# Values and sums of exponentials of one attention unit, side by side in one half of a slot

## What was changed

A new function `joined(b, s)` says for each slot whether the mix and the sums stand together in its first half ("first"), in its second ("last"), or as before (None). Image 1: first in slots 1, 2, 4, 5, 7, last in 3 and 6. Image 2: first in 0, 1, 2, 4, 5, 7, last in 3 and 6. Image 3: first in 2, 4, 5, 7, last in 3. The slots 6 of images 1 and 2 were together before, so 18 units are newly joined. In the slots of kind "first", ScalarE's `denominators` stand right behind the first exponentials, ahead of ScalarE's other work of the slot, and VectorE's `normalise` stands ahead of the second maxima, except in slot 5. In slot 0 of image 2, the second part of `q_image(3, 0)` moves behind the second shifted scores.

```diff
--- before.py
+++ after.py
@@ -123,6 +123,15 @@
 
     slots_of = FRONT_SLOTS_OF_1 if b == 0 else FRONT_SLOTS
     return b + 1 < B and slots_of.get(stage) == s
+
+
+def joined(b, s):
+
+    if not b or b == B:
+        return None
+    if s == 3 or s == 6 and b < B - 1:
+        return "last"
+    return "first" if s in (2, 4, 5, 7) or s == 1 and b < B - 1 or s == 0 and 2 <= b < B - 1 else None
 
 
 def dense_order():
@@ -999,8 +1008,10 @@
                     shifted(*unit_of(b, s, 2), 0)
                 if in_front(b, s, "off") and b == 0:
                     offsets(n)
-                if unit_of(b, s, 3) and (s != 6 or b == 0):
+                if unit_of(b, s, 3) and joined(b, s) != "last" and (s, b) != (6, B - 1):
                     values_mixed(*unit_of(b, s, 3))
+                if joined(b, s) == "first":
+                    values_summed(*unit_of(b, s, 3))
                 if s == 0 and fin:
                     sums1(mm)
                     mix1(mm, 0)
@@ -1015,7 +1026,7 @@
                 if s == 0 and b == 0:
                     value_rows(b)
                 if in_front(b, s, "qimg0"):
-                    q_image(n, 0, range(2) if fin else [1])
+                    q_image(n, 0, [0] if fin else [1])
                 if s == 1 and post:
                     mlp_rows(m, 0)
                 if s == 2 and cur and b:
@@ -1048,9 +1059,11 @@
                     conv(n, conv_halves(n)[0], STEPS_OF_1[1])
                 if unit_of(b, s, 2):
                     shifted(*unit_of(b, s, 2), 1)
-                if unit_of(b, s, 3) and s == 6 and b:
+                if in_front(b, s, "qimg0") and fin:
+                    q_image(n, 0, [1])
+                if joined(b, s) == "last" or (s, b) == (6, B - 1):
                     values_mixed(*unit_of(b, s, 3))
-                if unit_of(b, s, 3) and (s, b) != (6, B - 1):
+                if unit_of(b, s, 3) and joined(b, s) != "first" and (s, b) != (6, B - 1):
                     values_summed(*unit_of(b, s, 3))
                 if in_front(b, s, "qh1") and b == 0:
                     keys(n)
@@ -1329,6 +1342,8 @@
                     key_hi(n)
                 if unit_of(b, s, 2):
                     exps(*unit_of(b, s, 2), 0)
+                if joined(b, s) == "first":
+                    denominators(*unit_of(b, s, 3))
                 if s == 0 and post:
                     norm_turned(m, 0)
                 if s == 1 and post:
@@ -1344,7 +1359,7 @@
                     row_deviation(n + 1)
                 if unit_of(b, s, 2):
                     exps(*unit_of(b, s, 2), 1)
-                if unit_of(b, s, 3):
+                if unit_of(b, s, 3) and joined(b, s) != "first":
                     denominators(*unit_of(b, s, 3))
                 if in_front(b, s, "qh1") and b == 0:
                     key_hi(n)
@@ -1815,12 +1830,16 @@
                     if m == 0:
                         for_second.wait(dve)
                     g_projected(m)
+                if joined(b, s) == "first" and s != 5:
+                    normalise(*unit_of(b, s, 3))
                 if cur:
                     maxima(b, s, 1)
                 if b == 0 and s in (5, 6):
                     sampled(n, s - 5)
-                if unit_of(b, s, 3) and (s, b) != (6, B - 1):
+                if unit_of(b, s, 3) and (joined(b, s) != "first" or s == 5) and (s, b) != (6, B - 1):
                     normalise(*unit_of(b, s, 3))
+                if in_front(b, s, "qimg0") and fin:
+                    q_image(n, 0, [1])
                 if in_front(b, s, "qimg1"):
                     q_image(n, 1)
                 if s == 7 and b == 0:
```

## What the kernel has to compute

```python
q = layernorm(x) @ wq + bq
# offsets: depthwise 7x7 convolution of stride 2, gelu, 1x1 convolution, tanh; x is sampled there
kv = sampled @ wv + bv                                   # 256 positions
qh, kh, vh = heads(q @ mq_w + mq_b), heads(kv @ mk_w + mk_b), heads(kv @ mv_w + mv_b)   # 8 heads of 32
attn = softmax(einsum('bnqd,bnkd->bnqk', qh, kh))
z = einsum('bnqk,bnkd->bnqd', attn, vh) @ mo_w + mo_b + x
y = gelu(layernorm(z) @ mlp_w + mlp_b) + z
# second block: theta of all rows, phi and g pooled 2x2
attn1 = softmax(einsum('bnd,bmd->bnm', theta, phi))
out = y + (attn1 @ g @ w_o + b_o) * sigma
```

## The kernel as it stood

| | before |
|---|---|
| median of 3 runs | 492.38 us (491.51 to 494.83) |
| the profiled execution's own time | 492.23 us |
| its span | 490.4 us |
| TensorE matmul busy | 453.6 us, 92% of the span |
| VectorE / ScalarE / GpSimd busy | 288.3 (59%) / 211.8 (43%) / 108.5 us (22%) |
| granted clock of TensorE, mean | 0.993 |
| mix of values, L863, 512 matmuls | 34.3 us busy |
| sums of exponentials, L869, 512 matmuls | 34.2 us busy |
| share of TensorE in the chain that ended last | 59% |

### Its profile

How to read it: one execution, slowest core, us unless ns; L and a number is a source line. 1 busy time by engine, 2 the same in 40 slices (tenths; PEclk the granted TensorE clock), 3 DMA queues, 4 the chain that set the end, 5 groups by cost and what they waited for, 6 DMA issues and landing times.

```text
span 490.4 us, 9348 instructions
## 1 busy us (share of the span) xinstructions
PE 453.6 (92%) x3761; PEld 317.3 (65%) x3761; DVE 288.3 (59%) x617; ACT 211.8 (43%) x338; POOL 108.5 (22%) x149
## 2 busy tenths in 40 slices
PE   6899898898999899999899999999999898988976
PEld 5767665556576566766677666766767565665755
DVE  4629456869743477577644455576646648626343
ACT  1222203553553335855144336755363674663150
POOL 6600201321021003761012003761030031000000
PEclk9999999999999999999899999999999999999999
DMA  7499758667759901473158801473145200000112
GB/s 216 105 169 117 148 99 189 109 187 94 115 93 125 236 5 41 94 87 65 45 104 110 170 1 43 90 87 66 71 71 79 86 3 2 1 3 1 43 43 87
DMA packets 30488, 42.90 MB, mean 87 GB/s; under 512 B 6075, under 2 KB 21230, under 8 KB 30446
## 3 DMA queue, kind: packets, MB, share of 16 engines
q1 hardware_dynamic: 23742, 34.95, 38.7%
q0 software_dynamic: 3584, 4.50, 3.6%
q10 hardware_dynamic: 3120, 2.86, 2.9%
HBM read 16.16 MB, written 4.19 MB: 41 GB/s over the span
## 4 chain that ended last, share of the span: by engine, by line
PE 59%; DVE 16%; DMA 12%; ACT 5%; issue 5%; POOL 2%; SPq 1%; ACTq 0%; DVEq 0%; POOLq 0%
PE ps_d L778 7%; PE ps_d L903 6%; PE ps_d L880 5%; PE ps_d L980 5%; PE ps_s L827 5%; PE ps_v L863 4%; DMA xa<-in_x_dram 4%; PE ps_v L869 4%; PE ps_d L922 4%; PE ps_t L846 4%; PE ps_d L798 4%; PE ps_d L766 3%; DVE mx L1647 3%; DMA q_st<-mx_t 2%; DMA th_st<-mx_t 2%
## 5 line engine op out<-in xcount | busy, mean ns | idle before, releaser
L1257 ACT ACTIVATE prob<-ps_t 128x1024 f32<-128x1024 f32 x64 | 65.4, 1022 | 93.5 <-PE ps_t L846 92.0
L1647 DVE TENSOR_REDUCE mx<-ps_s 128x4 f32<-128x1024 f32 x64 | 78.1, 1221 | 22.6 <-PE ps_s L827 21.5
L1951 POOL DMA_DIRECT2D q_st<-mx_t x64 | 33.7, 528 | 246.7 <-ACT mx_t L1249 227.3
L778 PE MATMUL ps_d<-cstack,conv_w 128*32 128x256 f32 x1024 | 58.7, 380 | 1.5 <-issue 1.3
L827 PE MATMUL ps_s<-k_st,q_st 96*128 96x256 f32 x256 | 48.0, 309 | 6.2 <-DVE mx L1647 5.0
L778 PEld LDWEIGHTS ps_d<-cstack,conv_w 128*32 128x32 f32 x1024 | 34.6, 108 | 23.4 <-issue 3.8
L827 PEld LDWEIGHTS ps_s<-k_st,q_st 96*128 96x128 f32 x256 | 35.2, 189 | 18.5 <-DVE mx L1647 12.8
L846 PE MATMUL ps_t<-q_st,k_st 98*128 98x256 f32 x256 | 42.2, 287 | 3.5 <-DMA q_st<-mx_t 1.6
L846 PEld LDWEIGHTS ps_t<-q_st,k_st 98*128 98x128 f32 x256 | 35.0, 189 | 6.2 <-issue 2.8
L863 PE MATMUL ps_v<-prob,vh 128*32 128x256 f32 x512 | 34.3, 385 | 1.9 <-DVE att L1661 1.7
L1661 DVE TENSOR_TENSOR att<-ps_v,rden 128x256 f32<-128x256 f32 x32 | 13.5, 423 | 35.9 <-ACT rden L1268 35.8
(11 more groups left out here) (180 smaller groups left out, 738.8 us busy)
## 6 DMA issues: line engine op xcount, KB each, us to landing
q_st<-q_parts SPq DMA_DIRECT2D x42, 256.0 KB, 7.1
xa<-in_x_dram SPq DMA_DIRECT2D x8, 512.0 KB, 7.8
z_all<-in_x_dram SPq DMA_DIRECT2D x8, 512.0 KB, 7.9
out_dram<-z_all SPq DMA_DIRECT2D x8, 512.0 KB, 2.6
cstack<-qpad SPq DMA_DIRECT2D x22, 180.5 KB, 5.7
k_st<-cstack SPq DMA_DIRECT2D x23, 128.0 KB, 3.3
q_st<-z_all SPq DMA_DIRECT2D x6, 256.0 KB, 5.8
cstack<-att SPq DMA_DIRECT2D x6, 180.5 KB, 5.4
```

Source lines behind the costliest of these rows:

```text
L778: ins = pe.matmul(ps[32 * k:32 * k + 32, 0, :], conv_w[:, cb * 4 + k, y, x, :], cstack[:, cb, k, y:y + HG_, x:x + WG_], start=n == 0, stop ...
L1257: drain(act.activation(prob[:, u % 2, 2 * pr:2 * pr + 2].rearrange("p h m s -> p (h m) s"), ps_t[:], ACT.Exp), t_ring, "t", b, u, pr)
L1647: drain(dve.tensor_reduce(mx[:, u % 2, half, :], ps_s[:], AX.X, ALU.max), s_ring, "s", b, u, half)
```

## Timing with the edit

The edit saved 1.2% of the run time.

| | before | after |
|---|---|---|
| median of 6 runs each | 492.04 us (490.84 to 494.83) | 487.13 us (483.95 to 488.81) |
| ratio after/before | | 0.9881, 95% interval 0.9831 to 0.9930 |
| span of the profiled execution | 490.4 us | 482.1 us |
| its mean granted clock | 0.993 | 0.996 |

The kernel became 1.2% faster by the ratio; the medians lie 4.9 us apart.

The account below looks back on a forecast made before the run. The prediction took TensorE to bound the kernel's middle, and summed -2.3 - 1.6 - 0.5 + 4.3 = -0.1 us to nearly no change. It forecast 491.9 us, 80% between 488.5 and 494.5.

Parts of the forecast that it names:

- two blocks of 32-column matmuls a unit run together: On TensorE, two blocks of 16 matmuls together take 1.87 us against 2.00 apart: 0.13 us for each of 18 units, 2.3 us.
- waits in slots 5: In slot 5 the sums fill TensorE's wait for VectorE's first maxima: about 0.5 us in each of three images, 1.6 us.
- slot 0 of image 2: There the moved sums may fill a TensorE wait in the same way as in slot 5: some 0.5 us gained.
- slots 7: ScalarE's copy of the second attention's maxima, behind Ln and Exp, delays TensorE's DMA by 1.4 us: 4.3 us lost, three images.
- The prediction's own rival: DMA is late anyway, not from the copy, so slot 7 costs nothing: about 486 us; chance of over 1% faster 0.12.

## Review

### Why the prediction was wrong

The program runs in 8 slots an image, and each slot holds parts of several attention units; the lengths of slots and of stretches below are read from TensorE's timeline.

The prediction was 491.9 us, 488.5 to 494.5, from a sum of -2.3 (two blocks of 32-column matmuls a unit run together), -1.6 (waits in slots 5), -0.5 (slot 0 of image 2) and +4.3 us (slots 7). Measured were 487.13 us against 492.04. The direction of each term was right. Two sizes were off, both to the same side, and two terms were missing: a filled wait in slot 4 of image 3, and small waits that came back. (From the 492.38 us on record then, a sum of -0.1 gives 492.3 and not 491.9; the slip decides nothing, as both lie far above the result.) The prediction's own rival, 486 us, came near in number but not by its account: slot 7 did cost time, and the joined blocks gave more than twice their assumed price.

**The main cause of the gain, and the step that failed most, is the price of a separate run of 32-column matmuls on TensorE.** The mix and the sums of a unit are 16 such matmuls each; the change makes one run of them. The prediction put a separate run at 0.13 us, from the length of the two blocks alone: 1.87 us together, 2 x 1.00 apart. The slots show 0.32 to 0.35 us: the full-width matmuls on either side of a separate run also lose about 0.1 us each, the shifted scores ahead of it (0.57 instead of 0.48 us) and the dense products behind it (3.56 instead of 3.46 us). For 18 units that is 5.8 us instead of 2.3. With the two blocks taken apart again, both still in the first half of the slot and everything else as after, the kernel took 492.21 us, 0.9992 of the time before: the whole gain was gone.

**The waits in slot 5.** There the sums were to fill TensorE's wait for VectorE's first maxima: predicted 1.6 us, about 0.5 in each image. The slots are 0.75 us shorter each; less 0.32 for the run saved that is 0.43 us, 1.3 us in three images. That is near.

**Slot 0 of image 2 and one more like it.** Predicted was 0.5 us of filled waits. With joining confined to slots 1 to 4, slot 0 took 19.43 us, and 18.34 joined: 1.1 us, of which 0.8 are left when the run saved is taken off. In slot 4 of image 3 the prediction overlooked a wait of TensorE for VectorE's normalised rows. Before:

```profile
386.52 1.06 PE L890 MATMUL ps_d<-consts,zn 128*128 128x128 f32 x8 [1.05 <-DVE zn L1694]
```

and after:

```profile
382.23 1.06 PE L899 MATMUL ps_d<-consts,zn 128*128 128x128 f32 x8 [0.19 <-DVE zn L1709]
```

The sums of 0.87 us now stand ahead of it and fill it; the slot is 1.19 us shorter, the most of all that ran undisturbed.

**Slot 7.** Predicted was a loss of 1.4 us in each of three images, because ScalarE's copy of the second attention's maxima comes later, and with it the two DMAs into `th_st` for which TensorE waits. With the 0.32 of the run saved taken off, the slots lost 1.17 and 0.96 us in images 1 and 2 and nothing in image 3 (+0.85, +0.64 and -0.45 us in all): 2.0 us instead of 4.3. The copy did start 1.44 us later after the mix, as worked out. Two things were not as assumed. First, in image 3 TensorE had no wait for these DMAs before, so there was slack. Before, slot 7 of image 3:

```profile
415.02 0.52 POOL L1990 DMA_DIRECT2D th_st<-mx_t  x1 [0.37 <-ACT mx_t L1311]
...
415.83 0.52 POOL L1990 DMA_DIRECT2D th_st<-mx_t  x1 [0.30 <-DVE mx_t L1737]
...
418.94 0.81 PE L949 MATMUL ps_t<-th_st,ph_st 98*128 98x512 f32 x2
```

There the product starts 3.1 us after the second DMA is issued, behind the projection and without a wait; the DMA lands 1.6 us after its issue, so the slack is some 1.5 us. The prediction took the row of image 2 for all three. Second, in images 1 and 2 the later DMAs took less time, in image 2 above all: they landed 3.7 us after their issue before and 2.8 to 3.1 us after (image 1: 3.4 to 3.5 and 3.1 to 3.4). So in image 2 the product starts 6.83 us after the mix instead of 6.62; in image 1 it is 7.20 instead of 6.36, which is the whole of that slot's loss. The other 0.44 us of image 2 don't come from the copy: they lie ahead of the mix, where TensorE now waits for another DMA, that of the first attention's maxima. After:

```profile
326.06 0.74 PE L855 MATMUL ps_t<-q_st,k_st 98*128 98x256 f32 x4 [0.17 <-DMA q_st<-mx_t]
```

What shortened the DMAs was not isolated. In both images six DMAs of keys are issued over 3.8 us around that time (from 330.97 us before and 325.96 us after in image 2): before, the DMAs into `th_st` were issued among them, after, behind them; in image 3, which has no such DMAs of keys, they land in 1.6 us in either kernel. And of the 1.44 us only 0.58 come from Ln and Exp; the other 0.86 come from the transposes that now stand behind the sums, as the two kernels without Ln and Exp ahead of the copy show (2.28 and 2.29 us after the mix instead of 2.86).

**Small waits that came back.** TensorE runs faster and reaches VectorE's maxima sooner: slot 2 of images 2 and 3 didn't get 0.32 us shorter but 0.04 and 0.38 us longer. After, in image 3:

```profile
367.76 0.38 PE L844 MATMUL ps_d<-consts,mx 128*4 128x128 f32 x2 [0.51 <-DVE mx L1662]
```

Together with slot 6 (+0.44, +0.08 and +0.05 us) that gives back 1.6 us, which the prediction didn't have.

**What lies between the two profiled executions and not in the change.** TensorE's clock stood at 0.50 for some 3 us of before's execution. Windows of 2 us before (busy time of TensorE, weight loads, VectorE, ScalarE and GpSimd, then the granted clock):

```profile
238.00:240.00 2.00, 0.87 (x6) 0.63 (x7) 1.90 (x6) 0.78 (x1) 0.00 (x0) 1.00 0.02 4
240.00:242.00 2.00, 1.87 (x8) 1.43 (x7) 0.52 (x2) 0.78 (x1) 0.00 (x0) 0.74 0.29 115
242.00:244.00 2.00, 2.00 (x6) 1.56 (x5) 0.00 (x0) 0.00 (x0) 0.00 (x0) 0.50 0.37 147
244.00:246.00 2.00, 2.00 (x9) 1.73 (x9) 0.88 (x2) 0.00 (x0) 0.00 (x0) 0.90 0.00 0
```

The engine was busy 0.87 of 2.00 us just before it fell. The 16 products of the second attention took 5.41 us in it, against 3.72 us after: 1.7 us. That it is the execution and not the program is seen where joining is confined to slots 1 to 4. TensorE there has the gaps of before at the same place, was busy 0.86 of 2.00 us ahead of the products, and kept a granted clock of 1.00:

```profile
240.22 0.66 PE L901 MATMUL ps_d<-consts,zn 128*128 128x128 f32 x4 [0.57 <-DVE corners L1778]
241.64 0.66 PE L901 MATMUL ps_d<-consts,zn 128*128 128x128 f32 x4 [0.76 <-DVE z_all L1769]
242.42 3.72 PE L991 MATMUL ps_d<-gwo,zt 128*128 128x256 f32 x16
```

Another disturbance is in the convolution of slot 2 of image 1, before:

```profile
163.73 1.03 PE L778 MATMUL ps_d<-cstack,conv_w 128*32 128x256 f32 x10 [1.28 <-issue]
```

and in the kernel that takes the mix and the sums apart again:

```profile
167.30 1.89 PE L787 MATMUL ps_d<-cstack,conv_w 128*32 128x256 f32 x26 [1.48 <-issue]
```

"issue" means that the profile shows nothing that it waited for. In the kernel after and the other three this idle time isn't there, but the same 128 matmuls take 7.63 us instead of the 7.15 of the next convolution. Net it is 1.1 us. It stands in both kernels that have two runs in this slot and in none of the four that have one, with one execution of each; whether the order of the program avoids it or chance does stays open. The sum over the middle, from slot 1 of image 1 to the end of slot 7 of image 3, in us: runs saved -5.8, filled waits -1.3 (slot 5), -0.9 (slot 0 of image 2), -0.9 (slot 4 of image 3), and about -0.3 in other slots, given back +2.0 (slot 7) and +1.6 (slots 2 and 6), clock -1.7, convolution -1.1: -8.4, against 273.89 - 282.21 = -8.3 measured. Without the clock and the convolution it is -5.6, within the interval of the ratio (-3.4 to -8.3 us); -0.1 was predicted. Outside the middle no program differs, and two differences cancel: what comes ahead of slot 1 of image 1 took 139.6 us before and 141.3 after (142.1 to 144.4 in the other four executions), and what comes behind slot 7 of image 3 took 68.6 us before and 66.9 after, as before's clock fell to 0.50 a second time there (from about 452.6 us). After's fell once, at about 44.4 us.

### What to carry to other kernels

In this kernel, matmuls into 32-column groups that stand alone among full-width ones cost more than their own length: count the neighbours on both sides, best by the distance between two fixed points of the stream with and without the block, not by the block's rows; here it was 0.33 us a block of 16, two and a half times what the block's rows showed. Put such blocks side by side, and before a delay is charged to several places, look up each place's own wait, as one of three had 1.5 us of slack here.

### What the runs showed of the hardware that wasn't expected

- One entry into and exit from 32-column matmuls costs 0.33 us here. The starts of the rows put 0.1 us on the full-width matmuls ahead, 0.1 us on those behind and 0.13 us within the block.
- The spread of the granted clock goes with as much time as this whole change: the six runs after took 484.0 and 484.4 us at a mean clock of 0.996 and 0.995, 486.0 at 0.993, and 488.3 to 488.8 us at 0.982 to 0.986; the kernel before took 489.6 us at 1.000 and 495.8 at 0.979.
- The same instructions with the same gaps keep the clock in one execution and lose it in another. In the middle of before's execution it fell to 0.50 of full speed (1.2 of 2.4 GHz) behind gaps of 0.57 and 0.76 us in TensorE's stream, and rose again while TensorE was busy all the time; in the kernel with joining in slots 1 to 4 only it stayed at 1.00 behind the same two gaps. Near the end of the program, behind gaps of 0.97 and 1.19 us that all six executions have, it fell in three (before, two runs again, slots 1 to 4 only) and stayed at 1.00 in the other three. The Trainium skill, page "TensorE: Matmul & The Clock Gate", section "A second HAM failure mode: psum-queue depth-cycling", tells of a kernel whose TensorE falls back to the lower clock by frequent small gaps. The trace agrees in that the falls named here came behind gaps of 0.57 to 1.19 us, and shows besides that such gaps alone don't decide it.
- The DMAs of the maxima into `th_st` landed 1.6 us after their issue in image 3, and 2.8 to 3.7 us in images 1 and 2, where DMAs of keys are issued just ahead of them or around them. In image 2 the two were issued 1.4 and 1.2 us later after the mix than before, and TensorE's product behind them started 0.2 us later; what lies between was not isolated.
